# Group 0's x spectra and queries moved ahead of keys and values, its correlations in two banks

### What does this kernel compute?

```python
x = x + xattn(layernorm(x), ctx, ctx, Wq, bq, Wk, bk, Wv, bv, Wo, bo)
x = x + ffn(layernorm(x), ...)          # x, ctx: (16, 128, 128)

def xattn(queries, keys, values, ...):  # 8 heads of 16 channels: each channel stands alone
    q, k, v = queries @ Wq + bq, keys @ Wk + bk, values @ Wv + bv
    corr = irfft(rfft(q) * conj(rfft(k)))           # along the sequence, per channel
    weights, delay = top_k(corr, 9)
    c = softmax(weights)
    agg = sum over i of c[i] * roll(v, -delay[i])   # along the sequence
    return agg @ Wo + bo

def ffn(x, ...):                        # three trees q, k, v of depth 4 with 16 leaves
    each token is routed to one leaf; relu(x @ w1[leaf] + b1[leaf]) @ w2[leaf] + b2[leaf]
    return softmax(q @ k.T / sqrt(128)) @ v
```

### Which lines change?

Group 0's x spectra come directly behind its context spectra, ahead of the key projection, and the query projection comes ahead of the value projection. ScalarE's copies follow that order for the x spectra. The correlations of sequences 0 and 1 go to one bank as before (`turn[1]`), those of sequences 2 and 3 to another (`hid_ps[2]`, which held the queries), with a semaphore raised after each pair. VectorE's search over group 0 waits for the first pair, searches two sequences, and then waits for the second pair. Work, sizes and types stay as they are.

```diff
--- before.py
+++ after.py
@@ -277,6 +277,7 @@
         x_spec_ps, x_spec_done = sem("x_spec_ps"), sem("x_spec_done")
         k_ps, k_done, v_ps, v_done, q_ps = sem("k_ps"), sem("k_done"), sem("v_ps"), sem("v_done"), sem("q_ps")
         prod_done, corr_ps, top_done, less8_done = sem("prod_done"), sem("corr_ps"), sem("top_done"), sem("less8_done")
+        corr_half_ps = sem("corr_half_ps")
         neg_max_done, lag_exp_done, lag_w_done = sem("neg_max_done"), sem("lag_exp_done"), sem("lag_w_done")
         lag_wT_ps, lag_wT_done, w_spec_ps = sem("lag_wT_ps"), sem("lag_wT_done"), sem("w_spec_ps")
         prod2_done, agg_ps, agg_done = sem("prod2_done"), sem("agg_ps"), sem("agg_done")
@@ -307,6 +308,10 @@
 
         def q_bank(i):
             return (hid_ps[2], turn[1], turn[2], turn[2])[i]
+
+        def corr_of(i, b):
+
+            return by_seq(hid_ps[2] if i == 0 and b >= 2 else corr_bank(i))[:, b]
 
         def corr_bank(i):
             return turn[2] if i == 1 else turn[1]
@@ -534,6 +539,17 @@
                     pe.wait_ge(lag_exp_done, G)
                 project(x_spec, wq, bias_rows[0], dst).then_inc(q_ps, 1)
 
+            def correlate_first():
+
+                pe.wait_ge(table_in, 16)
+                for b in range(G):
+                    if b % 2 == 0:
+                        pe.wait_ge(prod_done, 3 * (b // 2 + 1))
+                    nc.tensor.matmul(corr_of(0, b), prod[:, b], cos, start=True, stop=False)
+                    last = nc.tensor.matmul(corr_of(0, b), prod_swap[:, b], neg_sin, start=False, stop=True)
+                    if b % 2 == 1:
+                        last.then_inc(corr_half_ps, 1)
+
             def inverse(dst, odd, halves=None):
 
                 for b in range(G):
@@ -545,9 +561,6 @@
 
             def correlate(i):
                 pe.wait_ge(table_in, 16)
-                if i == 0:
-                    inverse(corr_bank(0), neg_sin, prod_done).then_inc(corr_ps, 1)
-                    return
                 pe.wait_ge(prod_done, 3 * i + 6)
                 inverse(corr_bank(i), neg_sin).then_inc(corr_ps, 1)
 
@@ -758,12 +771,12 @@
 
             idle_products(11, mlp_ps[1])
             ctx_spectra(0, hid_ps[2])
+            x_spectra(0, turn[1])
             project_k(0, turn[2])
-            x_spectra(0, turn[1])
+            project_x(0, q_bank(0))
             project_v(0, turn[0])
-            project_x(0, q_bank(0))
             ctx_spectra(1, hid_ps[0])
-            correlate(0)
+            correlate_first()
             project_k(1, mlp_ps[0])
             project_v(1, mlp_ps[1])
             x_spectra(1, hid_ps[1])
@@ -821,7 +834,7 @@
 
                 act.wait_ge(less8_done, j + 1)
                 for b in range(G):
-                    nc.scalar.activation(lag_exp[:, b], by_seq(corr_bank(j))[:, b], ACT.Exp,
+                    nc.scalar.activation(lag_exp[:, b], corr_of(j, b), ACT.Exp,
                                          bias=neg_max[:, b:b + 1]).then_inc(lag_exp_done, 1)
 
             def guess_rstd(n, norm):
@@ -942,8 +955,8 @@
             copy(bias_sel[:], table[:, C_BIASSEL:C_BIASSEL + P]).then_inc(table_cast, 1)
             guess_rstd(0, 0)
             take_ctx_spectra(0, hid_ps[2])
+            take_x_spectra(0, turn[1])
             take_k(0, turn[2])
-            take_x_spectra(0, turn[1])
             take_v(0, turn[0])
             take_ctx_spectra(1, hid_ps[0])
             split_weights(w1_raw, w1_hi, w1_in, w1_hi_done, 0)
@@ -1062,15 +1075,18 @@
                     product(k_spec[:, j], q_bank(j), part, prod_done)
 
             def top_lags(j):
-                wait_alone(corr_ps, j + 1)
-                for b in range(G):
-                    last = nc.vector.max(top8[:, b], by_seq(corr_bank(j))[:, b])
+                if j > 0:
+                    wait_alone(corr_ps, j)
+                for b in range(G):
+                    if j == 0 and b % 2 == 0:
+                        wait_alone(corr_half_ps, b // 2 + 1)
+                    last = nc.vector.max(top8[:, b], corr_of(j, b))
                 last.then_inc(top_done, 1)
 
             def drop_eight(j):
                 wait_alone(top_done, j + 1)
                 for b in range(G):
-                    last = nc.vector.match_replace(corr_less8[:, b], top8[:, b], by_seq(corr_bank(j))[:, b], REMOVED)
+                    last = nc.vector.match_replace(corr_less8[:, b], top8[:, b], corr_of(j, b), REMOVED)
                 last.then_inc(less8_done, 1)
 
             def ninth_lag(j):
```

### Where does the old version spend its time?

How to read it: one execution, slowest core, us unless ns; L and a number is a source line. 1 busy time by engine, 2 the same in 40 slices (tenths; PEclk the granted TensorE clock), 3 DMA queues, 4 the chain that set the end, 5 groups by cost and what they waited for, 6 DMA issues and landing times.

```text
span 229.6 us, 3542 instructions
## 1 busy us (share of the span) xinstructions
PE 214.6 (93%) x1113; PEld 174.3 (76%) x1113; DVE 152.7 (66%) x377; ACT 143.2 (62%) x294; POOL 138.0 (60%) x131
## 2 busy tenths in 40 slices
PE   7888888999999899999999989999989999999983
PEld 6876776887888567778888667878867878888862
DVE  2558876796667894776679777685686537555522
ACT  3436663664834777586456697575568675888861
POOL 4391808588654757965546575178466812989850
PEclk9999999999999999999999999999999999999999
DMA  6999000039200000774300001962100039540001
GB/s 190 341 292 328 4 0 3 17 79 196 83 12 1 0 0 20 168 152 91 96 0 0 0 4 41 227 158 64 34 0 0 0 90 201 143 91 0 4 0 46
DMA packets 19171, 18.24 MB, mean 79 GB/s; under 512 B 1360, under 2 KB 18032, under 8 KB 19152
## 3 DMA queue, kind: packets, MB, share of 16 engines
q1 hardware_dynamic: 18960, 17.83, 31.4%
q10 hardware_dynamic: 192, 0.18, 0.3%
HBM read 16.56 MB, written 1.44 MB: 78 GB/s over the span
## 4 chain that ended last, share of the span: by engine, by line
PE 66%; DVE 17%; ACT 9%; issue 5%; DVEq 1%; POOL 0%; POOLq 0%
PE hid_ps L630 7%; PE hid_ps L628 7%; PE hid_ps L629 7%; PE mlp_ps L658 6%; PE mlp_ps L659 6%; PE mlp_ps L664 6%; DVE gated L1149 4%; ACT masked_hi L850 3%; ACT w_raw L872 2%; DVE x_norm L1006 2%; PE mlp_ps L484 2%; PE turn_ps L542 2%; PE hid_ps L637 2%; PE turn_ps L694 2%; PE turn_ps L543 2%
## 5 line engine op out<-in xcount | busy, mean ns | idle before, releaser
L461 POOL TENSOR_TENSOR masked_lo<-gated,masked_hi 128x512 fp32r<-128x512 f32 x76 | 97.3, 1292 | 60.2 <-ACT gated L856 59.2
L850 ACT ACTIVATE masked_hi<-gated 128x512 fp32r<-128x512 f32 x76 | 47.8, 630 | 50.6 <-DVE gated L1149 50.6
L1149 DVE SCALAR_TENSOR_TENSOR gated<-hid_ps,b_col,w_raw 128x512 f32<-128x512 f32 x76 | 55.9, 747 | 29.3 <-PE hid_ps L630 25.6
L856 ACT ACTIVATE gated<-gated 128x512 f32<-128x512 f32 x76 | 47.0, 618 | 0.0
L658 PE MATMUL mlp_ps<-masked_hi,w_hi 128*128 128x512 f32 x96 | 41.0, 427 | 0.0
L628 PE MATMUL hid_ps<-x_hi,w_hi 128*128 128x512 f32 x96 | 38.9, 405 | 0.0
L629 PE MATMUL hid_ps<-x_lo,w_hi 128*128 128x512 f32 x96 | 37.9, 395 | 0.0
L664 PE MATMUL mlp_ps<-masked_lo,w_hi 128*128 128x512 f32 x96 | 37.9, 395 | 0.0
L630 PE MATMUL hid_ps<-x_hi,w_lo 128*128 128x512 f32 x96 | 37.9, 395 | 0.0
L659 PE MATMUL mlp_ps<-masked_hi,w_lo 128*128 128x512 f32 x96 | 37.9, 394 | 0.0
L436 POOL TENSOR_TENSOR w_lo<-w_raw,w_hi 128x1024 fp32r<-128x1024 f32 x6 | 14.2, 2382 | 14.6 <-DVE sel_both L1276 6.1
(11 more groups left out here) (145 smaller groups left out, 321.1 us busy)
## 6 DMA issues: line engine op xcount, KB each, us to landing
w_raw<-leaf_rows_dram SPq DMA_DIRECT2D x38, 256.0 KB, 4.5
w_raw<-w_dram SPq DMA_DIRECT2D x6, 512.0 KB, 7.9
ctx_sb<-ctx_dram SPq DMA_DIRECT2D x4, 256.0 KB, 5.9
out_dram<-x_all SPq DMA_DIRECT2D x3, 256.0 KB, 2.3
x_all<-x_dram SPq DMA_DIRECT2D x2, 256.0 KB, 4.4
x_all<-x_dram SPq DMA_DIRECT2D x1, 512.0 KB, 9.9
sel_raw<-sel_rows_dram SPq DMA_DIRECT2D x1, 432.0 KB, 9.1
leaf_rows_dram<-sel_raw SPq DMA_DIRECT2D x4, 96.0 KB, 1.7
```

Source lines behind the costliest of these rows:

```text
L461: nc.gpsimd.tensor_tensor(masked_lo[:, s % BUFFERS], gated[n % GATED_BUFFERS][:], masked_hi[:, s % BUFFERS].bitcast(F32), ALU.subtract).th ...
L850: nc.scalar.activation(masked_hi[:, s % BUFFERS], source, ACT.Relu).then_inc(masked_hi_done, 1)
L856: nc.scalar.activation(buf, buf, ACT.Relu).then_inc(gated_relu_done, 1)
L1149: nc.vector.scalar_tensor_tensor(gated[n % GATED_BUFFERS][:], hid_ps[s % HID_BANKS][:], b1_col[:, s:s + 1], masks[load % MASK_BUFFERS][:, ...
```

### How long did it take before?

| what | value |
| --- | --- |
| time, median of 3 runs (lowest, highest) | 231.95 us (231.39, 232.11) |
| the profiled execution's own time | 231.35 us |
| its span | 229.6 us |
| TensorE (PE) busy, share of the span | 214.6 us, 93% |
| VectorE (DVE) busy | 152.7 us, 66% |
| ScalarE (ACT) busy | 143.2 us, 62% |
| GpSimd (POOL) busy | 138.0 us, 60% |
| granted TensorE clock | 1.00 |
| first matmul of the hidden units of group 0 starts at | 38.80 us |
| share of PE, DVE, ACT in the chain that ended last | 66%, 17%, 9% |

### What was predicted before the run?

One dependent chain through group 0, TensorE and VectorE taking turns, bounds the start of everything behind it. Starting the first product 1.3 us earlier, with nothing for the half search, gives 231.95 - 1.3 = 230.65 us; predicted 230.7, range 230.0 to 231.7.

### Did it help?

The kernel now needs 0.77% less time.

The changed kernel takes 230.13 us (median of 6 runs, 230.05 to 230.24), the kernel before, on the same chip, 231.99 us (median of 6, 231.39 to 232.22). The ratio is 0.9923, with a 95% interval of 0.9911 to 0.9936; between the medians lie 1.86 us, or 0.8%. The two profiled executions are closer to each other than the medians: 231.35 us before and 230.15 us after, so 1.20 us. The 0.66 us between the two differences is part of what has to be explained.

What follows compares the result with a forecast made beforehand.

Steps and rivals of the forecast that it cites:

- 1.3 us in all: Whole kernel: group 0's first product and TensorE's queue come 1.3 us earlier, and all of it reaches the end.
- a first product at 10.95 us: Group 0 on TensorE: first product starts near 10.95 us instead of 12.25, 1.3 us earlier.
- the stretch from the last normalised sequence to the end of its spectrum: Group 0's x spectra behind VectorE's normalisation: one 128-wide spectrum costs about 0.26 us.
- the forecast's own sum: Group 0's queries ready at 8.35 + 0.26 + 1.13 + 1.13, some 10.9 us: one spectrum, then two projections.
- That step: Group 0's lag weights meet TensorE's queue of ten idle products, so the half search adds nothing to the 1.3 us.
- the forecast of 20.4 us for the queue of the changed kernel: TensorE ahead of the lag weights' first turn: the queue moves by only 1.3 us, to about 20.4.
- the 15.3 forecast: VectorE's lag search over group 0 ends near 15.3 us instead of 17.14, a gain of 1.85 us.
- 14.7: Group 0's correlations on TensorE: the two halves end near 13.8 and 14.7 us.
- the 19.8 forecast: Group 0's lag weights would be ready at 19.8 us, ahead of TensorE's queue at about 20.4.
- a danger to the new order, with 234 us: TensorE slowed for 4 us by waiting for normalised x behind the warm-up: about 234 us; chance of slower 0.09.
- behind 21 us nothing of the gain is given back: Behind group 0's head, TensorE is busy nearly throughout, so the 1.3 us should reach the end.

### Why was the prediction right in direction and range, and what it mis-sized?

The forecast was 230.7 us, in 230.0 to 231.7; measured were 230.13 us, 1.86 us below the kernel before. The main cause is the one forecast: group 0's queries are ready sooner because the x spectra and the query projection no longer stand behind the key and value projections on TensorE. With the new order alone the kernel took 230.62 us beside 231.54, 0.9 us less, and measured from the start of the normalisation its span was 1.0 us shorter than before. The gain has three parts; the first two are shown by leaving out one half of the change at a time, the third is in part argued. Forecast were 1.3 us in all, and the traces differ by 1.2. That is partly luck: the order brought 0.3 us less than forecast, and the half search 0.25 us more than nothing. It is luck too that the further 0.6 us between the medians, which the sum has no term for, left the time inside the range, 0.13 us from its lower end.

**The order, about 1.0 us.** Forecast was a first product at 10.95 us, 1.3 us earlier; it came at 11.29 us, 0.96 us earlier. The term that was mis-sized is the stretch from the last normalised sequence to the end of its spectrum: 0.26 us were put in, taken from a stream of such products, but between the end of the normalisation at 8.39 us and the end of the x spectra at 8.93 us lie 0.54 us. With that in its place the forecast's own sum comes out: 8.39 + 0.54 + 1.13 + 1.13 = 11.19 us, and the query projection ends at 11.18, 0.11 us ahead of the first product. A likely reason is that in a stream each product starts before the printed end of the one ahead, while the first one behind a wait has none to overlap with. TensorE's queue moved by 0.97 us with it.

**The half search, about 0.25 us, where nothing was forecast.** The forecast put the half search at nothing, since ten idle products hold TensorE's queue until 21.60 us and earlier weights would only wait for it. That step failed. With the two banks and the half search in the old order the kernel took 231.17 us beside 231.54, and the lag weights' turn came 0.24 us earlier against the first product; put on top of the new order they brought 0.28 us, counted from the start of the normalisation. Two readings were wrong. In the kernel before, the turn at 21.68 us did not wait for the queue but for the weights, which were ready at 21.63 us (20.94 + 0.69): the modelled ends of TensorE's groups overlap their followers, so a queue that is only full starts its next group 0.16 us ahead of the printed end (20.46 us against 18.07 + 2.55 = 20.62 in the changed kernel), while behind a true wait it starts after it (21.68 against 21.60 before). By the same 0.16 us the queue of the kernel before was free at about 21.44 us, an estimate, and that is 0.24 us before the turn. So the forecast of 20.4 us for the queue of the changed kernel, where the turn started at 20.46, came out of two errors that cancelled: the moment at which the queue was free before, taken 0.24 us too late (21.68), and its shift, taken 0.33 us too large (1.3). And the half search saved VectorE 0.8 us and not 0.4 to 0.55: from the first product to the lag weights it took 8.69 us before and 7.89 after, of which 0.4 us is the earlier end of the last maximum and the rest the idle half microsecond named in the last section. The search itself ended at 15.78 us, not at the 15.3 forecast, because the second pair of correlations ended at 15.18 and not 14.7; that idle stretch made up for it, so the weights were ready at 19.87 us, as good as the 19.8 forecast, again by two errors. The part of the step that held is that the idle products cap the gain: with five of them instead of ten in the changed kernel, TensorE waited for the weights and their turn came another 0.54 us earlier, counted from the start of the normalisation; the median fell by only 0.2 us, to 229.94.

**A late warm-up that costs the new order less, most likely the remaining 0.6 us between medians.** The forecast took its rows from one trace of the kernel before, whose execution took 231.35 us, less than any of the six timed ones (231.39 to 232.22, median 231.99), and took off what it read there from the median. TensorE warms up on idle products ahead of its first useful work. It starts at a lower rate (0.43 us for a product of 512 columns, 0.23 later), and when it rises differs from execution to execution. In the old order everything hangs on the context spectra, the first products behind the warm-up: in the execution of the two banks with the old order in which they took 1.62 us instead of 1.05, and started 0.29 us later, the key projection and all behind it came 0.86 us later. In the new order the next thing on TensorE waits for the normalised x anyway, so that the spectra have room: 0.55 us in the trace of the changed kernel. Holding the warm-up back in both orders took the kernel before from 231.43 to 232.44 us, while the changed kernel took 230.44 us on the same chip, 0.3 above its 230.13 on another. Its context spectra took 1.91 us, and from the normalisation to the end it spent as long as without (221.1 us); the normalisation started 0.51 us later there, which helped to hide them. The price of a late rise was foreseen only as a danger to the new order, with 234 us; it is mostly the old one that pays; no run of the changed kernel came near 234 us. That a slower execution of the unaltered kernel before looks like this inside is argued from these traces and from its two heights of time (about 231.4 and 232.2 us); both traces of it are of the lower height. A rival stays open: in seven of eight slower executions the mean granted clock was 0.996 or 0.997, in the 15 faster ones beside them 1.000. In the traces here a mean below 1.00 came only from the last 0.4 to 1.5 us, when TensorE had no work left; whether it did so in those eight as well is not known.

The Trainium skill, in "TensorE: Matmul & The Clock Gate", Part 1 (The HAM clock gate), says of this warm-up that one and the same kernel shows a different number of slow products from run to run, because the watch over TensorE's activity runs on independently of when a kernel begins. The traces here agree: behind the same eleven idle products the same eight context products took 1.05, 1.16, 1.32 and 1.62 us in different executions.

What held without correction: behind 21 us nothing of the gain is given back. From the first hidden units to the end of the span it is 190.8 us before (229.6 - 38.80) and 190.9 after (228.4 - 37.53).

### What carries over to other kernels?

Put first on an in-order engine what the longest dependent chain needs, and let what only has to be done sometime (here the values) stand behind it; measure the gain on a chain with an anchor, such as an instruction that lies on the chain in both traces, before comparing spans. Where two inputs meet at an engine, work that waits for the later one hides the scatter of the other as far as its room goes (0.55 us here), and that may be worth as much in the median as a wait is in a trace; know the scatter of the kernel before ahead of sizing a gain from a single trace. Filler work on a queue that a faster producer is to feed has to be shortened with it, or it becomes the bound: here it keeps 0.5 us of what the half search made. Shorten it with care: with the new order alone and five idle products instead of ten, four of ten runs took 231.9 to 232.2 us beside 230.6 to 231.1 of the others, for a reason that no trace shows.

### What did the runs show that was not expected?

- TensorE's granted clock stands at 1.00 (its level of 2.4 GHz) in every stretch of the first 8 us, also where the idle products follow one another every 0.43 us, 512 columns at 1.2 GHz, and later ones every 0.23 us. In the head of this kernel the rate is to be read from the durations of the products. Where the clock's row does fall, to 0.50 in the last 0.6 us of the changed kernel, TensorE has nothing left to do.
- VectorE stands idle for 0.50 to 0.53 us ahead of the lag weights of group 0 in both orders, in all five traces where the correlations lie in one bank, with no wait in the trace that ends so late; in all four traces with two banks the gap is gone. What it is was not tested and stays open; it is about half of what the half search saved on VectorE.
- The start of x_norm moved between 7.19 and 7.78 us with the arrival of the biases (VectorE folds them ahead of its statistics of x), and in the new order that reached the end one to one: the changed kernel as it is and with the late warm-up differ by 0.5 us in span and by nothing from x_norm on.
